# Two tail norms with tokens on partitions, imaginary sums on GpSimd, 34 products of zeros in the attention parts, and new orders of all queues

### Which function is being tuned?

```python
x = x + _layernorm(attention_layers(_layernorm(x)))      # 6 layers: softmax(q), softmax(k), context, ff 4x leaky
x = x + _layernorm(spiking(_layernorm(x)))               # h = relu(x W_fc)^2, 5 steps, mean of the spikes
x = x + _layernorm(states(_layernorm(x)))                # below
x = x + _layernorm(gated(_layernorm(x)))                 # below

def states(x):
    u = transpose(x @ Win.T + bin_)
    k_f = rfft(k, n=2 * L)                               # k: sums of decaying exponentials
    y = irfft(rfft(u, n=2 * L) * k_f)[..., :L] + u * Dp
    return transpose(y) @ Wout.T + bout

def gated(x):
    x_prev = shifted by one token
    r = sigmoid((mu_r * x + (1 - mu_r) * x_prev) @ W_r)
    k = (mu_k * x + (1 - mu_k) * x_prev) @ W_k
    return r * (square(relu(k)) @ W_v)

def _layernorm(x, eps=1e-05):
    return (x - mean(x)) / sqrt(var(x) + eps)            # over the 128 channels
```

### What does the change do?

- The norm at the input of the state-space part (`STATES_IN`): the input product reads the stream itself, `X2C`, with no wait for the norm. The variance product yields one column per tile of 128 tokens, with tokens on partitions, so that Ln and Exp run over 128x2. `input_bias` multiplies by the reciprocal root of its token and adds the bias in one instruction per tile.
- The norm of the gated output (`GATED`): the centring product gives tokens on partitions. VectorE takes the variance with `bn_stats` and `bn_aggr`, ScalarE takes Ln and Exp over 128x2, and VectorE multiplies and adds the stream. The stream `X3C` is transposed ahead of the gates (`last_turn`), and ScalarE copies it with the input's mean added (`last_copy`).
- The imaginary sums of the spectra move from VectorE to GpSimd.
- The attention parts have 34 more TensorE instructions `idle_query` and `idle_key`, each a product of zeros of 256 bf16 columns: 24 of the first and 10 of the second. They write where a later product writes.
- The order of the calls changes in all five lists. VectorE's changes only around `kernel_bands` and in the tail.

In the diff below, the orders are cut to the tail and to one stretch of the attention parts.

```diff
-        X1C, X2C, X3C, XF, TMP, YM, XN3, OUT = XA, ET, VS, QD, KN, EK, XN, QE
+        X1C, X2C, X3C, X3T, TMP, YM, OUT = XA, ET, VS, QD, KN, EK, QE
+        ULV, URS = sb("ULV", TILES), sb("URS", TILES)
+        GMV = sb("GMV", 2 * TILES)
...
+            def idle_query(i):
+                pe.wait_ge(s["et"], i + 1)
+                mm(left(B[i % 2]), ZERO[:, 0:P], ZERO[:, 0:HALF])
+
+            def idle_key(i):
+                pe.wait_ge(s["resid2"], i - 1)
+                mm(left(A[i % 2]), ZERO[:, 0:P], ZERO[:, 0:HALF])
...
             def tail_variance(k, h):
                 pe.wait_ge(s["t_sq"], norm(k, h))
+                if k == STATES_IN:
+                    for n, j in enumerate(tiles_of(h)):
+                        last = mm(A[h][:, n:n + 1], tile(SQ[k % 2], j), MEAN[:, 0:1])
+                    last.then_inc(s["t_var"], 1)
+                    return
                 mm(left(tail_bank(k)[h]), MEAN[:, :], half(SQ[k % 2], h)).then_inc(s["t_var"], 1)
...
             def project_in(h):
-                pe.wait_ge(s["xn3"], h + 1)
+                pe.wait_ge(s["x2"], h + 1)
                 for n, j in enumerate(tiles_of(h)):
-                    last = mm(tile(B[h], n), tile(XN3, j), WINT)
+                    last = mm(tile(B[h], n), tile(X2C, j), WINT)
...
             def inverse(blk):
                 pe.wait_ge(s["spectra"], blk % 2 + 1)
+                pe.wait_ge(s["imaginary"], blk % 2 + 1)
...
             def gated_centre(h):
                 pe.wait_ge(s["gv"], h + 1)
-                mm(left(B[h]), CENT, half(GV, h)).then_inc(s["gc_ps"], 1)
+                for n, j in enumerate(tiles_of(h)):
+                    last = mm(tile(B[h], n), tile(GV, j), CENT)
+                last.then_inc(s["gc_ps"], 1)
 
             def last_turn(h):
-                pe.wait_ge(s["xf"], h + 1)
-                transposes(left(A[h]), half(XF, h)).then_inc(s["xf_T"], 1)
-
-
-            start(); warm(1); offsets_turn(); input_turn(0); warm(1); input_turn(1); warm(2); variance1(0); keys(0)
+                pe.wait_ge(s["x3"], h + 1)
+                pe.wait_ge(s["pr"], 2)
+                transposes(half(pPREP, h), half(X3C, h)).then_inc(s["x3_T"], 1)
...
-            second(7, 3); variance1(8); kernel_slice(36); kernel_slice(37); hidden_bias_product(5, 0)
-            hidden_bias_product(5, 1); variance1(9); keys(8); keys(9); kernel_slice(38); kernel_slice(39); queries(8)
-            values(8); hidden_bias_product(5, 2); weights_turn(8); hidden_bias_product(5, 3); queries(9); values(9)
-            context(8); weights_turn(9); kernel_slice(40); kernel_slice(41); kernel_slice(42); context(9); merge(8)
-            kernel_slice(43); queries_turn(8); merge(9); kernel_slice(44); output_bias(5); kernel_slice(45)
-            kernel_slice(46); attend(8); kernel_slice(47); kernel_slice(48); kernel_slice(49); queries_turn(9)
-            hidden(8, 0); hidden(8, 1); attend(9); hidden(8, 2); variance2(8); hidden(9, 0); variance2(9)
-            hidden(9, 2); hidden(8, 3); hidden(9, 1); hidden(9, 3); second(8, 0); second(8, 1); second(8, 2)
...
+            second(7, 2); second(7, 3); hidden_bias_product(5, 0); idle_key(8); variance1(8); kernel_slice(34)
+            kernel_slice(35); idle_key(9); kernel_slice(36); keys(8); variance1(9); hidden_bias_product(5, 1)
+            hidden_bias_product(5, 2); keys(9); queries(8); values(8); weights_turn(8); hidden_bias_product(5, 3)
+            kernel_slice(37); values(9); context(8); queries(9); weights_turn(9); kernel_slice(38); kernel_slice(39)
+            idle_query(8); merge(8); context(9); output_bias(5); kernel_slice(40); queries_turn(8); merge(9)
+            kernel_slice(41); kernel_slice(42); idle_query(8); kernel_slice(43); attend(8); kernel_slice(44)
+            idle_query(9); kernel_slice(45); kernel_slice(46); idle_query(9); hidden(8, 0); queries_turn(9)
+            hidden(8, 2); variance2(8); attend(9); hidden(8, 1); hidden(8, 3); hidden(9, 0); hidden(9, 2)
+            variance2(9); hidden(9, 1); hidden(9, 3); second(8, 0); second(8, 1); second(8, 2); second(8, 3)
...
-            tail_variance(COUNT, 1); spectrum(3); spectrum(4); tail_variance(STATES_IN, 0)
-            tail_variance(STATES_IN, 1); spectrum(5); spectrum(6); project_in(0); project_in(1); spectrum(7)
...
+            spiking_second(1, 1); spiking_second(1, 2); spiking_second(1, 3); count(0); spectrum(2); count(1)
+            tail_variance(COUNT, 0); tail_variance(COUNT, 1); spectrum(3); spectrum(4); project_in(0); spectrum(5)
+            tail_variance(STATES_IN, 0); tail_variance(STATES_IN, 1); project_in(1); spectrum(6); spectrum(7)
             spectrum(8); output_offset(); transform(0); transform(1); inverse(2); inverse(0); inverse(3); inverse(1)
             warm(6); project_out(0); project_out(1); tail_variance(STATES_OUT, 0); tail_variance(STATES_OUT, 1)
-            warm(7); tail_variance(SHIFT, 0); tail_variance(SHIFT, 1); warm(1); warm(1); warm(1); gate(0); key(0)
-            key(1); gate(1); value(0); value(1); gated_centre(0); gated_centre(1); tail_variance(GATED, 0)
-            tail_variance(GATED, 1); warm(4); warm(1); last_turn(0); last_turn(1)
+            warm(7); tail_variance(SHIFT, 0); warm(1); warm(1); tail_variance(SHIFT, 1); last_turn(0); last_turn(1)
+            warm(1); gate(0); key(0); key(1); gate(1); value(0); value(1); gated_centre(0); gated_centre(1); warm(4)
...
+            def imaginary(g):
+                pool.wait_ge(s["pr"], g + 1)
+                im = blocks(YF[:, SEQ:2 * SEQ], g)
+                tt(im, im, blocks(PR, g), ALU.add).then_inc(s["imaginary"], 1)
...
                 act.wait_ge(s["t_var"], norm(k, h))
+                if k == STATES_IN:
+                    a = slice(2 * h, 2 * h + 2)
+                    activation(ULV[:, a], A[h][:, 0:2], ACT.Ln, bias=eps[:, 0:1]).then_inc(s["t_lv"], 1)
+                    act.wait_ge(s["t_lv"], norm(k, h))
+                    activation(URS[:, a], ULV[:, a], ACT.Exp, scale=power).then_inc(s["t_rs"], 1)
+                    return
...
             def last_copy(h):
-                act.wait_ge(s["xf_T"], h + 1)
-                for n, j in enumerate(tiles_of(h)):
-                    last = activation(tile(OUT, j), tile(A[h], n), ACT.Identity, bias=IMV[:, 2 * j:2 * j + 1])
-                last.then_inc(s["done"], 1)
...
+                act.wait_ge(s["x3_T"], HALVES)
+                for j in tiles_of(h):
+                    last = activation(tile(X3T, j), tile(pPREP, j), ACT.Identity, bias=IMV[:, 2 * j:2 * j + 1])
+                last.then_inc(s["x3_tm"], 1)
+
+            def output_root(h):
+                act.wait_ge(s["g_var"], h + 1)
+                a = slice(2 * h, 2 * h + 2)
+                var = GMV[:, 4 * h:4 * h + 4].rearrange("p (j t) -> p j t", t=2)[:, :, 1]
+                activation(ILV[:, a], var, ACT.Ln, bias=EPSC[:, 0:1]).then_inc(s["g_rs"], 1)
+                act.wait_ge(s["g_rs"], 2 * h + 1)
+                activation(IRS[:, a], ILV[:, a], ACT.Exp, scale=-0.5).then_inc(s["g_rs"], 1)
...
-            tail_square(SHIFT, 1); tail_root(SHIFT, 0); tail_root(SHIFT, 1); gate_exp(0); gate_sigmoid(0); key_relu(0)
-            key_relu(1); gate_exp(1); gate_sigmoid(1); tail_square(GATED, 0); tail_square(GATED, 1)
-            tail_root(GATED, 0); tail_root(GATED, 1); last_copy(0); last_copy(1)
...
+            tail_square(SHIFT, 0); tail_square(SHIFT, 1); tail_root(SHIFT, 0); tail_root(SHIFT, 1); gate_exp(0)
+            key_relu(0); gate_sigmoid(0); key_relu(1); gate_exp(1); gate_sigmoid(1); last_copy(0); last_copy(1)
+            output_root(0); output_root(1)
...
-            def state_normal(h):
-                dve.wait_ge(s["t_rs"], norm(STATES_IN, h))
-                tt(half(XN3, h), half(X2C, h), half(RS[STATES_IN % 2], h), ALU.mult).then_inc(s["xn3"], 1)
-
             def input_bias(h):
                 dve.wait_ge(s["u_ps"], h + 1)
-                tt(tiles(half(U, h)), tiles(left(B[h])), BIN[:, :].unsqueeze(1).broadcast_to([P, TILES // 2, P]),
-                   ALU.add).then_inc(s["u_sum"], 1)
+                dve.wait_ge(s["t_rs"], norm(STATES_IN, h))
+                for n, j in enumerate(tiles_of(h)):
+                    last = stt(out=tile(U, j), in0=tile(B[h], n), scalar=URS[:, j:j + 1], in1=BIN[:, :], op0=ALU.mult, op1=ALU.add)
+                last.then_inc(s["u_sum"], 1)
...
             def spectra(g):
                 dve.wait_ge(s["pr"], g + 1)
-                re, im = blocks(YF[:, 0:SEQ], g), blocks(YF[:, SEQ:2 * SEQ], g)
-                tt(re, re, blocks(PI, g), ALU.subtract)
-                tt(im, im, blocks(PR, g), ALU.add).then_inc(s["spectra"], 1)
+                re = blocks(YF[:, 0:SEQ], g)
+                tt(re, re, blocks(PI, g), ALU.subtract).then_inc(s["spectra"], 1)
...
+            def output_stats(h):
+                dve.wait_ge(s["gc_ps"], h + 1)
+                for n, j in enumerate(tiles_of(h)):
```

(133 more changed lines are left out.)

101 lines of the change are left out of this document (9 added, 92 removed).

### Where does the old version spend its time?

The page is one execution under the profiler, slowest core; times in us unless marked ns, Lnnn a source line. Parts: engine busy times, 40 slices in busy tenths (PEclk is TensorE's granted clock), DMA queues, the critical chain, the costliest instruction groups (busy, mean ns, idle before and its releaser), DMA issues.

```text
span 173.4 us, 2935 instructions; the slowest of 8 cores (172.1 to 173.4 us)
## 1 busy us (share of the span) xinstructions
PE 163.1 (94%) x945; PEld 134.5 (78%) x947; DVE 103.1 (59%) x328; ACT 116.3 (67%) x321; POOL 52.0 (30%) x98
## 2 busy tenths in 40 slices
PE   7999899999999999999999999999999789888982
PEld 2479687998889888998899889978787578643840
DVE  0749858885558464754468274848768467744232
ACT  2277599847968697858778497679694850128672
POOL 2019894439966960650022102400000000000000
PEclk9999999999999999999999999999999999999999
DMA  4899998000000000000000000000000000000002
GB/s 151 171 307 317 354 361 317 30 2 4 0 0 0 4 2 0 2 4 0 0 0 0 4 0 0 0 4 2 2 0 0 0 4 0 0 0 0 0 4 60
DMA packets 2691, 9.12 MB, mean 53 GB/s; under 512 B 242, under 2 KB 1651, under 8 KB 2548
## 3 DMA queue, kind: packets, MB, share of 16 engines
q1 hardware_dynamic: 2530, 8.67, 15.9%
q10 hardware_dynamic: 146, 0.27, 0.4%
HBM read 8.67 MB, written 0.26 MB: 51 GB/s over the span
## 4 chain that ended last, share of the span: by engine, by line
PE 83%; DVE 8%; ACT 6%; issue 1%; ACTq 0%
PE PS L251 79%; PE PS L255 4%; ACT LV L661 1%; ACT RS L661 1%; ACT SQ L661 1%; ACT E L661 1%; DVE KN L1070 1%; DVE KN L1068 1%; DVE XS L992 1%; DVE QD L1073 0%; DVE VS L1073 0%; DVE E L1120 0%; DVE E L1111 0%; DVE E L1114 0%; ACT QE L661 0%
## 5 line engine op out<-in xcount | busy, mean ns | idle before, releaser
L251 PE MATMUL PS<-SQ,MEAN 128*128 128x256 f32 x76 | 23.7, 398 | 1.8 <-ACT SQ L661 1.6
L251 PE MATMUL PS<-XS,W1F 128*128 128x256 f32 x96 | 24.5, 382 | 0.8 <-DVE XS L992 0.8
L251 PE MATMUL PS<-HL,LAYER 128*128 128x256 f32 x96 | 22.5, 380 | 0.0
L251 PEld LDWEIGHTS PS<-XS,W1F 128*128 128x128 f32 x96 | 17.3, 190 | 4.1 <-issue 1.5
L251 PEld LDWEIGHTS PS<-HL,LAYER 128*128 128x128 f32 x96 | 17.9, 189 | 3.0 <-ACT HL L661 0.3
L661 ACT ACTIVATE LV<-PS,EPSC 128x256 f32<-128x256 f32 x36 | 16.8, 468 | 4.0 <-PE PS L251 3.8
L251 PEld LDWEIGHTS PS<-CE,E 128*128 128x128 f32 x128 | 18.1, 192 | 0.6
L251 PEld LDWEIGHTS PS<-SQ,MEAN 128*128 128x128 f32 x76 | 12.8, 189 | 7.1 <-ACT SQ L661 5.8
L606 POOL TENSOR_SCALAR XA<-XN,LAYER 128x256 f32<-128x256 f32 x12 | 6.7, 556 | 38.9 <-DVE XN L944 38.9
L251 PE MATMUL PS<-CE,E 128*128 128x8 f32 x128 | 16.8, 235 | 0.0
L661 ACT ACTIVATE RS<-LV 128x256 f32<-128x256 f32 x38 | 15.8, 417 | 1.2
(11 more groups left out here) (188 smaller groups left out, 342.6 us busy)
## 6 DMA issues: line engine op xcount, KB each, us to landing
LAYER<-in_layers SPq DMA_DIRECT2D x5, 770.0 KB, 13.6
LATE<-in_tail SPq DMA_DIRECT2D x1, 3137.5 KB, 23.5
LAYER<-in_layers SPq DMA_DIRECT2D x1, 576.0 KB, 7.5
XIN<-in_x SPq DMA_DIRECT2D x2, 128.0 KB, 3.6
CONST<-in_early ACTq DMA_DIRECT2D x1, 256.0 KB, 3.5
out<-QE SPq DMA_DIRECT2D x2, 128.0 KB, 1.9
LAYER<-in_layers SPq DMA_DIRECT2D x1, 194.0 KB, 3.8
STATE<-in_ssm SPq DMA_DIRECT2D x1, 128.0 KB
```

Of the source, the lines that this page charges most:

```text
L251: return nc.tensor.matmul(o, l, r, start=start, stop=stop, skip_group_check=True)
```

### How long did it take before?

| what | value |
| --- | --- |
| median of 3 runs | 174.82 us (174.78 to 175.17) |
| the profiled execution | 175.2 us |
| its span on the slowest core | 173.4 us (cores: 172.1 to 173.4) |
| granted TensorE clock | 1.00 in every slice |
| TensorE busy | 163.1 us (94%), 945 instructions |
| ScalarE busy | 116.3 us (67%) |
| VectorE busy | 103.1 us (59%) |
| GpSimd busy | 52.0 us (30%); none after the attention parts |
| chain that ended last, by engine | TensorE 83%, VectorE 8%, ScalarE 6% |
| one GpSimd product of 128x256 f32 (L612, mean) | 622 ns |

### What was expected?

TensorE was taken to set the pace in the attention parts, a chain of short waits over all engines in the tail. Tail gain 3.8 - 1.5 products + 0.3 orders = 2.6 us, giving 172.2 us, range 170.3 to 174.5 us.

### Did it help?

Run time went down by 0.81%.

The changed kernel takes 173.58 us (median of 4 runs, 173.52 to 173.61), against 174.99 us for the kernel before in the same comparison: a ratio of 0.9919, with a 95% interval of 0.9902 to 0.9937. It is faster by 0.8%. Later comparisons had 13 and 7 runs of the kernel before, with medians of 175.15 and 175.17 us.

A forecast was written before the change was run, and what follows sets the result against it.

The forecast's parts named there:

- The end: End of the tail, last centring product to last output tile: 4.28 us estimated to become 1.9 us, a gain of 2.4 us.
- The state-space input: At the state-space input a 0.44 us norm product per half and one long Ln and Exp leave the chain: 1.1 us gain.
- one product of the norm for each half: At the state-space input, a norm product of 0.44 us for each half was said to leave the chain.
- The imaginary sums on GpSimd: On the spectra VectorE loses 0.43 us of sums per group, GpSimd needs about 0.62 us for the last: 0.3 us gain.
- The 34 products of zeros: In the attention parts, 0.12 us each, 4.2 us for all; many fall in hidden gaps, so 1.5 us cost.
- TensorE has hardly a gap: Attention parts: TensorE busy for all but 0.01 us of the 48 us from 60 to 108, so the products cost something.
- The new orders: The changed call orders were counted as a gain of 0.3 us, beside the products' cost of 1.5 us.
- The net of 1.2 us: Attention parts: 1.5 us cost of the products of zeros, set against 0.3 us gain from the orders.
- the tail's 3.4 us where 3.8 us were predicted: The tail together, end, state-space input and spectra, was predicted to take about 3.8 us less.
- The way to the other side: TensorE has no slack, the full 4.2 us come and the state-space gain is lost: 176.3 us; slower had chance 0.11.

### Why the prediction held its range and was wrong on the attention parts

The prediction said 172.2 us, a gain of 2.6 us, with a range of 170.3 to 174.5 us, and faster at 0.80. The time is 173.58 us against 174.99 us, a gain of 1.41 us: inside the range, but little more than half of the gain. The main cause of the measured gain is the shorter tail, about 3.4 us, of which the new norm at the end gives 2.26 us and the new norm at the state-space input 1.35 us, less 0.29 us that the state-space part behind it takes longer; 1.4 us are lost again to the new orders and products of the attention parts, and 0.4 us outside the span. That makes 1.6 us; measured were 1.41 us, and 1.57 us against the median of 175.15 us that the kernel before had in a later comparison. With the attention orders of before and the tail as changed, the kernel took 172.40 us. With the old norm at the end and all else as changed, it took 175.52 us, which is the whole gain and a little more. No run put the norm at the state-space input back alone, so its 1.35 us are read from the two traces.

- **The end, predicted gain 2.4 us: right inside the span.** From the last centring product to the last output tile it took 4.28 us before and takes 2.02 us now, where the prediction had 1.9 us for it. Eight short operations replace a queue of long ones, and the transposes and copies, which took the last 1.17 us before, no longer stand at the end. No run separates the two. Of the 2.26 us the measured time got 1.94 us.
- **The state-space input, predicted gain 1.1 us with the spectra still to be finished: right in size.** The stretch from the stream to the biased input fell by 1.35 us. The forward transform then waits for the last spectrum copy (142.59 us) and the output offset (143.40 us): from the biased input to the transform it is 1.92 us where it was 1.61 us, which takes 0.31 us back and leaves 1.04 us. The prediction took off one product of the norm for each half; in the chain of waits before, only that of the second half stands (0.44 us at 140.25), so its terms do not fit the chain as well as their sum does.
- **The imaginary sums on GpSimd, predicted gain 0.3 us: this gain did not come.** From the first product of the spectra to the first sum behind the odd inverse transforms it took 6.41 us before (145.57 to 151.98) and takes 6.39 us now (145.77 to 152.16). VectorE is rid of 0.34 us for each group, but GpSimd needs 0.96 us for one, not the 0.62 us that was taken from another of its operations:

```profile
L669 POOL TENSOR_TENSOR E<-E 128x256 f32<-128x256 f32 x2 | 1.9, 963 | 34.6 <-DVE E L1154 34.6
```

  The last sum ends at 149.06 + 0.96 = 150.02 us, and the weight loads of the last inverse transforms start at 150.13 us: 4.36 us after the first product of the spectra, where it was 4.38 us. The missing 0.34 us are what the sum takes longer than was counted. No run put these sums back alone. The Trainium skill, "GPSIMD Engine Reference", section "4.1 Engine selection", puts GpSimd at about twice VectorE's time for elementwise operations with two inputs. The trace agrees: 0.96 us, against 0.42 us for the same sum on VectorE before.
- **The 34 products of zeros, predicted cost 1.5 us: wrong in size.** They cost 0.27 us in all; without them the kernel took 173.31 us. The step that failed is the one from "TensorE is busy for all but 0.01 us of 48" to "TensorE has hardly a gap", by which more than a third of the products' full 4.2 us was charged. Busy time counts a matmul to its modelled end: with the products away, TensorE was still shown busy for 93.93 of 94.50 us, against 94.21 us with them. The Trainium skill, "Perfetto Trace Analysis", section "Identifying the Most-Contended Engine", says that matmul busy time is not a good measure of how close TensorE is to its limit, because pipelined matmuls look smaller in the trace. The run without the products agrees that it is a poor measure; here it hid room.
- **The new orders, predicted gain 0.3 us: wrong in sign.** They cost 1.1 us, the 1.4 us of the attention parts less the 0.27 us of the products. Nearly all of it is layer 0: with its old order, and without the 4 products of zeros in it, the way from the copied input to the end of the layer takes 0.85 us less, and the layers behind it keep their length. In the changed kernel the transposes of the keys had moved behind the values of the second half, started 1.2 us later, and the merged matrix came 0.75 us later. That these transposes are the piece that counts is read from the timelines and not shown by a run; the runs put back the whole order of the layer on three engines. In layers 1 to 5 some 0.3 us are left that no run traces to one move.
- **Two errors cancelled, by luck.** The net of 1.2 us that was charged to the attention parts came out as 1.4 us, with nearly all of the cost on the other cause. The figure was near for the wrong reason.
- **What was not foreseen:** the measured time is longer than the slowest core's span by 1.74 to 1.91 us in all runs with the old norm at the end, and by 2.11 to 2.23 us in all with the new one, 0.4 us that the gain lacks. With four semaphores fewer it was still 2.15 to 2.18 us. This and the tail's 3.4 us where 3.8 us were predicted are the larger part of what the forecast of 2.6 us had too much.

The way to the other side named in the prediction, products at their full 4.2 us and an input gain lost to unfinished spectra (176.3 us), did not happen: the products cost 0.27 us, and the spectra took 0.3 us of the 1.35 us.

### What carries over to other kernels?

At the end of this chain a norm with tokens on partitions was the shorter one: its statistics and roots are two columns wide, no transpose stands behind them, and 4.28 us of queued wide operations became 2.02 us. Whether an engine that is shown busy throughout has room can be found by taking the fillers out: here 34 products were worth 0.27 us. An order that is good for a steady layer must be looked at by itself where the pipeline fills; calls put ahead of the first transposes went with a merged matrix 0.75 us later, and nothing behind it gave that back.

### What did the runs show of the hardware that was not expected?

- The time beyond the slowest core's span follows the kernel's end and is not scatter: 1.74 to 1.91 us (old end) against 2.11 to 2.23 us (new end), with no overlap in the 55 executions whose spans are known. With the old end put back alone it went from 2.12 to 2.21 us to 1.75 to 1.84 us. It doesn't follow the number of semaphores, nor the count of TensorE instructions (2.14 to 2.17 us with 34 fewer). The cause is open.
- GpSimd takes 0.96 us for a sum of two full 128x256 tensors, but 0.62 us for a product of that size where one operand is 16 columns, each repeated over 16 elements. VectorE's operations beside it kept their 0.41 to 0.43 us.
- Stretches between fixed events repeat within a few hundredths of a us over most cores and over kernels with the same calls there (some cores are up to 0.4 us longer in the first layer), while the start scatters by up to 0.75 us between the medians of kernels that hardly differ there. A difference of 0.2 us is to be read from the stretches, not from the time.
